# A graph network of two layers: set-up of the message pass placed in the stage before it, and two maxima over partitions taken by a transpose and DVE

## What was changed

Most of the set-up that stood at the head of the messages now stands at the end of the statistics block: the ones, zeros and casts and the first keys on DVE, the zeroing of the sums on ACT, the products of first targets on PE, and the first loads of edge attributes, targets and window rows on SP. The iota is made by POOL in the first stage, into the end of `sT`. The two reductions over the partitions on POOL are gone: each partition makes its own verdict on DVE, PE transposes the column into a row, and DVE takes the minimum of it.

```diff
@@ first stage, POOL
+                g.iota(iota_f, [[1, KW]], base=0, channel_multiplier=0,
+                       allow_small_or_imprecise_dtypes=True)
@@ statistics, POOL, after the gathers
-                g.wait_ge(viol_ok, 6)
-                g.partition_all_reduce(flag_f[:, 6:12], flag_f[:, 0:6], P, RMAX).then_inc(viol_all, 1)
@@ statistics, SP, after the stores
+                sp.wait_ge(cst_mm, 1)
+                sp.dma_start(rk[:, 0, :, :].rearrange("p s e -> p (s e)"),
+                             attr_rows[:, 0:HP * ES].unsqueeze(0).to_broadcast([PARTS, PARTS * KE, HP * ES])).then_inc(r_land[0], 16)
+                for k in range(2):
+                    base = sp.value_load(base_i[:, k:k + 1], min_val=0, max_val=N - 1)
+                    sp.dma_start(dstbc[C:P, k, :], a["dst_row"][:, k * ES:(k + 1) * ES].partition_broadcast(W)).then_inc(d_land[k], 16)
+                    sp.dma_start(wraw[C:P, k, :], b_tab[bass.ds(base, W), :]).then_inc(w_land[k], 16)
@@ statistics, PE, at its end
+                pe.wait_ge(viol_row, 1)
+                pe.transpose(bank[6][0:1, 0:P], flag_f[:, 1:2], ident[:, :]).then_inc(viol_tr, 1)
+                pe.wait_ge(e_relu.sem, e_relu.at(ITER * (EG // 2) + (SREST + 1) // 2 - 1))
+                for b in range(STREAMS):
+                    gs = d.early[b * NEB:(b + 1) * NEB]
+                    ins = pe.matmul(bank[b][:, 0:len(gs) * GT].rearrange("p (n j) -> p n j", j=GT), ones[0:1, :],
+                                    dst_e[0:1, gs[0]:gs[-1] + 1, :], start=True, stop=True)
+                ins.then_inc(n_first, 1)
@@ statistics, ACT, at its end
+                act.wait_ge(viol_row, 1)
+                for q in range(4):
+                    if q == 3:
+                        act.wait_ge(k_made, MB + 4)
+                    act.activation(sT[0:C + 1, q * NP // 4:(q + 1) * NP // 4],
+                                   ident[0:C + 1, P - 1:P].to_broadcast([C + 1, NP // 4]), ACT.Copy, scale=0.0).then_inc(zero_done, 1)
+                act.wait_ge(zero_done, 4)
@@ statistics, DVE, before the coefficients
+                dve.wait_ge(viol_ok, 6)
+                f_link(dve.tensor_tensor(flag_f[:, 6:12], flag_f[:, 0:6], limits[:, :], ALU.is_le))
+                dve.tensor_reduce(flag_f[:, 1:2], flag_f[:, 6:12], AX, ALU.min).then_inc(viol_row, 1)
@@ statistics, DVE, at its end
-                dve.wait_ge(viol_all, 1)
-                f_link(dve.tensor_tensor(flag_f[:, 6:12], flag_f[:, 6:12], limits[:, :], ALU.is_le))
-                f_link(dve.tensor_reduce(flag_f[:, 0:1], flag_f[:, 6:12], AX, ALU.min))
+                dve.wait_ge(viol_tr, 1)
+                f_link(dve.tensor_reduce(flag_f[0:1, 0:1], bank[6][0:1, 0:P], AX, ALU.min))
                 f_link(dve.tensor_copy(flag_i[:, :], flag_f[0:1, 0:1]))
+                for b in range(MB):
+                    dve.memset(mo[:, b, :, W + C:W + C + 1], 1.0).then_inc(k_made, 1)
+                dve.memset(acc[:, :, :], 0.0).then_inc(k_made, 1)
+                dve.memset(stage_rows.rearrange("p b (h s) -> p (b h) s", s=P // 2)[:, :, QS // 2:P // 2], 0.0).then_inc(k_made, 1)
+                dve.tensor_copy(iota_ke, iota_f).then_inc(k_made, 1)
+                dve.tensor_copy(iota_le, iota_p[:, :]).then_inc(k_made, 1)
+                dve.wait_ge(n_first, 1)
+                for b in range(STREAMS):
+                    gs = d.early[b * NEB:(b + 1) * NEB]
+                    dve.tensor_tensor(rel_e[:, b * NEB:b * NEB + len(gs), :], dst_e[:, gs[0]:gs[-1] + 1, :],
+                                      bank[b][:, 0:len(gs) * GT].rearrange("p (n j) -> p n j", j=GT), ALU.subtract).then_inc(k_made, 1)
+                dve.wait_ge(k_made, MB + 4 + STREAMS)
+                early_keys(dve, 0)
+                for place in range(PER_STEP):
+                    early_onehots(dve, 0, place)
@@ messages, loads on SP (load_targets and load_window alike; load_pair leaves out block 0)
-            if msgs.absent(i, k):
+            if msgs.absent(i, k) or MT * i + k < 2:
                 return
@@ messages, POOL, at its head
-                    g.iota(iota_e, [[1, KW]], base=0, channel_multiplier=0,
-                           allow_small_or_imprecise_dtypes=True).then_inc(n_iota, 1)
-                    for b in range(MB):
-                        g.memset(mo[:, b, :, W + C:W + C + 1], 1.0).then_inc(one_ok, 1)
-                    g.memset(stage[:, :, :, QS:P].rearrange("p b h s -> p (b h) s"), 0.0).then_inc(pad_ok, 1)
-                    g.memset(sT[0:C + 1, HALF:NP], 0.0).then_inc(m0, 1)
@@ messages, PE, after the burst
-                    for b in range(STREAMS):
-                        gs = d.early[b * NEB:(b + 1) * NEB]
-                        ins = pe.matmul(bank[8 - STREAMS + b][:, 0:len(gs) * GT].rearrange("p (n j) -> p n j", j=GT), ones[0:1, :],
-                                        dst_e[0:1, gs[0]:gs[-1] + 1, :], start=True, stop=True)
-                    ins.then_inc(n_first, 1)
-                    pe.wait_ge(n_rel, 2)
@@ messages, ACT, at its head
-                    act.activation(sT[0:C + 1, 0:HALF], ident[0:C + 1, P - 1:P].to_broadcast([C + 1, HALF]), ACT.Copy).then_inc(m0, 1)
@@ messages, DVE, at its head
-                    dve.memset(acc[:, :, :], 0.0).then_inc(acc0, 1)
-                    dve.wait_ge(acc0, 1)
-                    dve.wait_ge(n_iota, 1)
-                    dve.tensor_copy(iota_ke, iota_e).then_inc(n_rel, 1)
-                    ...
-                    early_keys(dve, 0)
-                    for place in range(PER_STEP):
-                        early_onehots(dve, 0, place)
@@ layer, DVE
-                dve.tensor_reduce(low_peak[:, 0:1], low_max[:, :], AX, ALU.max).then_inc(q_peak, 1)
+                link(dve.tensor_reduce(low_peak[:, 0:1], low_max[:, :], AX, ALU.max))
+                dve.tensor_scalar(low_peak[:, 1:2], low_peak[:, 0:1], COUNT_MAX, None, ALU.is_le).then_inc(q_peak, 1)
...
                 dve.tensor_scalar(col(TMP2), col(TMP2), 0.0, None, ALU.max).then_inc(q_row, 1)
+                dve.tensor_reduce(low_peak[0:1, 2:3], bank[7][0:1, P:2 * P], AX, ALU.min).then_inc(q_ok, 1)
+                dve.wait_ge(q_ok, 1)
+                dve.tensor_tensor(low_peak[0:1, 3:4], low_peak[0:1, 2:3], flag_f[0:1, 0:1], ALU.mult).then_inc(q_ok, 1)
...
                 layer.run(dve, step, 7)
-                dve.wait_ge(q_peaks, 1)
-                dve.tensor_scalar(low_peak[:, 2:3], low_peak[:, 1:2], COUNT_MAX, None, ALU.is_le).then_inc(q_ok, 1)
-                dve.wait_ge(q_ok, 1)
-                dve.tensor_tensor(low_peak[:, 3:4], low_peak[:, 2:3], flag_f[:, 0:1], ALU.mult).then_inc(q_ok, 1)
                 dve.wait_ge(q_ok, 2)
@@ layer, PE, at its head
+                pe.wait_ge(q_peak, 1)
+                pe.transpose(bank[7][0:1, P:2 * P], low_peak[:, 1:2], ident[:, :])
@@ layer, POOL, after its loads
-                g.wait_ge(q_peak, 1)
-                g.partition_all_reduce(low_peak[:, 1:2], low_peak[:, 0:1], P, RMAX).then_inc(q_peaks, 1)
```

More of the change, by code:

```diff
@@ L273, in gnn_kernel @@
         SH = S // 2
+        KW = (N // P + 1) * SLOT
+        iota_f = sT[:, NP - KW:NP]
         dst_tiles = a["dst_row"][:, 0:TD * TILE]
@@ L486, in gnn_kernel @@
         viol_ok = sem("viol_ok")
-        viol_all = sem("viol_all")
+        viol_row = sem("viol_row")
+        viol_tr = sem("viol_tr")
+        est_read = sem("est_read")
+        flags_read = sem("flags_read")
+        zero_done = sem("zero_done")
+        k_made = sem("k_made")
         f_v = sem("f_v")
@@ L505, in gnn_kernel @@
         NSTAT = -(-N // CH)
+        HP = 2
+        g_land = [sem(f"g_land{k}") for k in range(4)]
+        r_land = [sem(f"r_land{k}") for k in range(2)]
+        d_land = [sem(f"d_land{k}") for k in range(2)]
+        MT = 2 * SPILL
+        msgs = Turns(SV, MT)
+        wraw = x_flat[:, 2 * ES:2 * ES + 2 * C].rearrange("p (b c) -> p b c", b=2)
+        x_load = sem("x_load")
+        w_ok = signal("w_ok", 2)
+        w_land = [sem(f"w_land{k}") for k in range(2)]
+        r_mm = signal("r_mm", 4)
@@ new lines, in gnn_kernel @@
+        r_ok = signal("r_ok", 2)
+        ohT_ok = signal("ohT_ok", 4)
+        oh_ok = signal("oh_ok", 0)
+        m_mm = signal("m_mm", 2)
+        m_pre = signal("m_pre", 4)
+        m_ok = signal("m_ok", 2)
+        s_mm = signal("s_mm", 4)
+        s_add = signal("s_add", 2)
+        q_acc = sem("q_acc")
+        X1 = 2 * ES + 2 * C
+        msum = acc[0:C, 0:1, :].rearrange("p t c -> p (t c)")
+        HI = N // P + 1
+        HB = KW // 2
+        NE = d.NE
+        X2 = X1 + (NE * GT + 1) // 2
@@ new lines, in gnn_kernel @@
+        X3 = X2 + 2 * HI * P // 4
+        X5 = X3 + KW
+        rel_e = x_flat[:, X1:X2].bitcast(BF16)[:, 0:NE * GT].rearrange("p (n j) -> p n j", j=GT)
+        stage = x_flat[:, X2:X3].bitcast(F8).rearrange("p (b h s) -> p b h s", b=2, h=HI)
+        stage_rows = x_flat[:, X2:X3].bitcast(BF16).rearrange("p (b f) -> p b f", b=2)
```

(90 more changed lines are left out.)

## The computation

```python
def _L0_gnn_ref(x, edge_index, edge_attr, ...):
    node_feat = _mlp(x, W_node, b_node, g_node, beta_node)
    edge_feat = _mlp(edge_attr, W_edge, b_edge, g_edge, beta_edge)
    row, col = (edge_index[0], edge_index[1])
    message = jnp.concatenate([x[row], x[col], edge_feat], axis=1)
    message = _mlp(message, W_msg, b_msg, g_msg, beta_msg)   # relu, then normalised over all edges
    agg = jax.ops.segment_sum(message, col, num_segments=node_feat.shape[0])
    return agg + node_feat
...
def _L1_gnn_ref(x, W_gcn, W1, b1, W2, b2, edge_index):
    features = _gcn_conv(x, W_gcn, edge_index, n_nodes)
    update = jax.nn.relu(features @ W1 + b1) @ W2 + b2
    return x + update
...
h = jnp.maximum(_layernorm(x, axis=-1), 0.0)
x = x + _L0_gnn_ref(h, ...)
h = jnp.maximum(_layernorm(x, axis=-1), 0.0)
x = x + _L1_gnn_ref(h, ...)
```

## The kernel as it stood

| | us |
|---|---|
| median of 3 runs (5397.35 to 5403.83) | 5400.26 |
| the profiled execution's own time | 5406.46 |
| its span, first to last instruction | 5404.4 |

### Profiler output for the unedited kernel

The page is one execution under the profiler, slowest core; times in us unless marked ns, Lnnn a source line. Parts: engine busy times, 40 slices in busy tenths (PEclk is TensorE's granted clock), DMA queues, the critical chain, the costliest instruction groups (busy, mean ns, idle before and its releaser), DMA issues. The chain is left out here.

```text
span 5404.4 us, 121177 instructions
## 1 busy us (share of the span) xinstructions
PE 4482.3 (83%) x34828; PEld 3244.0 (60%) x34828; DVE 3672.8 (68%) x12821; ACT 3334.1 (62%) x7086; POOL 3855.4 (71%) x3988
## 2 busy tenths in 40 slices
PE   6787847888888888888888888888888798999998
PEld 5421115666666666666665665666666676888888
DVE  3699966777777776777777777777777664444444
ACT  3587855766666666666676676666666543444442
POOL 2777775777777777777777777777777645777772
PEclk7555557888888888888889888888888757999997
DMA  4754543444444444444444444444444414666664
GB/s 141 223 137 133 137 108 92 122 122 121 112 119 122 121 121 120 121 122 121 121 122 123 122 121 118 113 122 120 122 122 122 131 38 129 216 210 213 209 214 174
DMA packets 374047, 729.27 MB, mean 135 GB/s; under 512 B 155476, under 2 KB 228132, under 8 KB 360340
## 3 DMA queue, kind: packets, MB, share of 16 engines
q1 hardware_dynamic: 216732, 362.57, 20.5%
q0 software_dynamic: 123184, 169.03, 14.7%
q10 hardware_dynamic: 33480, 189.91, 9.7%
HBM read 502.83 MB, written 218.24 MB: 133 GB/s over the span
## 5 line engine op out<-in xcount | busy, mean ns | idle before, releaser
L1006 POOL DMA_INDIRECT gbuf<-a_tab,src_i x2672 | 2615.2, 979 | 847.4 <-issue 734.1
L1201 ACT ACTIVATE x_all<-psum 128x588 fp8e4<-128x588 f32 x2100 | 1454.5, 695 | 838.5 <-PE psum L1188 818.5
L1125 PE MATMUL psum<-mo 128*97 128x128 f32 x6448 | 1026.7, 308 | 7.2 <-DVE acc L1139 7.2
L1106 DVE TENSOR_TENSOR pre<-psum,gbuf 128x384 f32<-128x384 f32 x806 | 449.3, 557 | 843.1 <-issue 469.3
L1093 PE MATMUL psum<-rhs,lhs 128*128 128x96 f32 x6448 | 971.0, 301 | 0.0
L1125 PEld LDWEIGHTS psum<-mo 128*97 128x97 f32 x6448 | 836.7, 183 | 217.8 <-issue 210.5
L1093 PEld LDWEIGHTS psum<-rhs,lhs 128*128 128x128 f32 x6448 | 921.4, 219 | 63.7 <-issue 7.9
L1991 POOL DMA_INDIRECT sq<-t_tab,src_i x620 | 611.7, 987 | 188.9 <-issue 141.1
L1188 PE MATMUL psum<-sq,wide_rows 128*128 128x294 bf16 x2100 | 484.9, 318 | 313.9 <-DVE wide_rows L1177 306.2
L1188 PE MATMUL psum<-x_all,wide_rows 128*128 128x294 bf16 x2100 | 486.9, 319 | 298.3 <-DVE wide_rows L1177 292.1
L647 POOL DMA_INDIRECT gbuf<-a_tab,src_i x536 | 511.7, 955 | 226.0 <-issue 161.4
(11 more groups left out here) (259 smaller groups left out, 5982.1 us busy)
## 6 DMA issues: line engine op xcount, KB each, us to landing
adj_tab<-x_all ACTq DMA_DIRECT2D x100, 1568.0 KB
gbuf<-a_tab,src_i POOLq DMA_INDIRECT x3224
x_all<-dst_row SPq DMA_DIRECT2D x806, 64.0 KB
nf<-adj_tab SPq DMA_DIRECT2D x50, 896.0 KB
x_all<-adj_tab SPq DMA_DIRECT2D x50, 800.0 KB
gbuf<-adj_tab SPq DMA_DIRECT2D x50, 768.0 KB
x_all<-attr_parts SPq DMA_DIRECT2D x403, 72.0 KB
x_all<-attr_parts ACTq DMA_DIRECT2D x795, 36.0 KB
```

What stands on the lines that cost most here:

```text
L1006: g.indirect_dma_start(gbuf[:, k % 4, t, :], None, a_tab[:, :], bass.IndirectOffsetOnAxis(ap=src_i[:, first + t:first + t + 1], axis=0)).t ...
L1106: dve.tensor_tensor(pre[:, k % 2, :, :], ps_m(k), gbuf[:, k % 4, :, :], ALU.add).then_inc(m_pre.sem, 1)
L1125: ins = pe.matmul(ps_s(k), mo[:, k % MB, t, W:W + C + 1], mo[:, k % MB, t, 0:W + C], start=(t == 0), stop=(t == SUP - 1))
L1201: act.activation(stage[:, e % 2, :, j * SLOT:(j + 1) * SLOT].rearrange("p (b h) s -> p b h s", b=2), ps_e(n).rearrange("p b (h s) -> p b h ...
```

## A guess before measuring

The prediction took POOL to bound the end of the statistics and set-up the start of the messages. Its terms: 5400.3 - 18.4 (4.9 + 13.5) + 0.5 = 5382 us, range 5374 to 5394.

## Measured

About level: a run takes 0.36% less time than it did.

| | before | after |
|---|---|---|
| median, us | 5400.3 (5397.3 to 5403.83, 6 runs) | 5377.36 (5375.41 to 5388.76, 6 runs) |
| span of the profiled execution, us | 5404.4 | 5374.7 |
| ratio of the times, 95% interval | | 0.9964 [0.9953, 0.9974] |

The ratio is 19.4 us of 5400.3, by the interval 14 to 25 us. Timed again with other runs of the kernel before, the changed kernel gave 0.9964 [0.9950, 0.9977]. The two profiled executions lie 29.7 us apart, more than the times do: the one before took 5406.46 us, 6 us above its median.

The account below looks back on a forecast made before the run.

Parts of the forecast that it names:

- the end of the statistics is bound by POOL: End of the statistics: DVE finishes at about 763.6 us, POOL gathers until 809.7 us; ending at the last landing saves 4.9 us.
- the moved set-up costs nothing behind POOL's gathers: Tail of the statistics: roughly 25 us of moved work fits free into 46 us where DVE, ACT and PE idle.
- counting can begin where the burst ends: Head of the messages: with keys, zeros and first loads ready, the first count moves from 838.0 to 824.5 us, saving 13.5 us.
- in the layer POOL's maximum is off the path: Layer stage: replacing POOL's maximum gains nothing, since POOL's next work waits 6.88 us for DVE's mean anyway.
- the new check costs 0.5 us net: Layer stage: three short DVE operations near the head of DVE's chain, two fewer at its end, about +0.5 us.
- the shift lasts to the end: Messages: a steady pipeline whose first gather waits for the first sum, so the earlier start carries through to the end.
- A lower clock: Messages, 838 to 4304 us: lower granted clock could make steps 0.6% slower, losing 21 us, giving 5403 us; no separate chance.

## Looking back

### Why the prediction held, and which step of it failed

The main cause of the measured 19.4 us (14 to 25) is that set-up and a maximum over partitions left the path between the last gather of the statistics and the first count of the messages: 29.2 us before, 10.2 us after, 10.3 us in a second profile, so 19.0 us of the gain; the layer, by its marks, gave 1.4 to 2.1 us more. Each part was timed without the other: with only that maximum taken from POOL the kernel took 12 us less (7 to 17), with only the set-up moved and the layer's maximum still replaced 9 and 12 us less (4 to 15, 7 to 17).

- Forecast: the end of the statistics is bound by POOL, and 4.9 us of it, from the last gather's landing to the flag, leave the path. The mechanism is right, and the size is 5.9 us (11.18 to 5.30 us from last gather to burst). The landing had been put at 811.5 us, too late. In the kernel before, the busy share of the DMA engines, in tenths and in 40 slices of 0.2 us from 808 us, ends 0.7 us sooner, at 810.8 us:

```profile
DMA  8000048000007200000000000000000000000000
```

- Forecast: the moved set-up costs nothing behind POOL's gathers. This held: DVE's part ended at 773.9 us, the first loads had gone out by 794.0 us, and POOL's last gather ended at 807.6 us.
- Forecast: counting can begin where the burst ends, 13.5 us more. It measured 13.1 us (18.03 to 4.94). The forecast gave all of it to moved work, though. With only the maximum taken from POOL and the set-up left in place, 4.5 us of it went as well, since the iota (the index ramp that POOL writes and DVE then casts) no longer waited 6.9 us for a reconfigured POOL. That is why the two parts overlap: from last gather to first count the traces gave 10.5 us with the maximum alone replaced, 12.9 to 13.6 us with the set-up alone moved, and 19.0 us with both. The Trainium skill, in GPSIMD Engine Reference, section 2.1, says that the first call to a freshly loaded kernel of that engine pays some 6 us, unseen in the profile. The trace agrees in size, with 5.7 us ahead of this maximum and 6.9 us ahead of the iota behind it; ahead of the layer's maximum it was 8.7 us (4310.1 to 4318.80 us).
- Forecast: in the layer POOL's maximum is off the path, as its next work waits 6.88 us for DVE's mean anyway, and the new check costs 0.5 us net. This is the step that failed. The layer took 1.4 us less, and in every profile with the transpose there 204.2 to 204.8 us, against 206.2 to 206.7 with POOL's maximum. The row that misled held two subtractions under one idle time. The kernel before, timelines of POOL and DVE there:

```profile
4318.80 0.38 POOL L1904 PARTITION_ALL_REDUCE low_peak<-low_peak  x1 [9.02 <-issue]
...
4323.25 0.17 DVE L1614 TENSOR_SCALAR mean<-mean 128x4 f32<-128x4 f32 x1
...
4325.49 0.17 DVE L1614 TENSOR_SCALAR mean<-mean 128x4 f32<-128x4 f32 x1
```

The first mean was there at 4323.42 us, and POOL began at 4326.05, 6.87 us after its maximum ended: it was reconfiguring again, and the wait was put down to the mean that came last. The source view of that subtraction has the configuration, at the maximum's end:

```profile
L1630 POOLq MODIFY_POOL_CONFIG  x2: 83/83/83, 4319.1 to 4319.2; - x2
```

After the change POOL began 0.15 us behind the first mean:

```profile
4294.99 0.17 DVE L1607 TENSOR_SCALAR mean<-mean 128x4 f32<-128x4 f32 x1
4295.31 0.82 POOL L1623 TENSOR_TENSOR nf<-x_all,mean 128x384 f32<-128x384 f32 x1 [13.85 <-DVE mean L1607]
```

- Forecast: the shift lasts to the end. Nothing in the profiles of the changed kernel shows it given back: the long message pass took 3408.9 us before and 3406.5 and 3402.5 us after. A lower clock had been named as one way to lose it; what came was a higher clock in the first blocks, in one of two profiles of the changed kernel, worth 4.8 us there. Keeping the clock up in the kernel before, with 60 unused matmuls in PE's idle time, gave 5.3 us in its trace but no gain that the times show (ratio 0.9998 [0.9989, 1.0008]). So the clock is shown as the cause of faster first blocks in a trace, and not as part of the measured gain; without it the terms sum to 5.9 + 13.1 + 1.4 = 20.4 us, within the 14 to 25 us of the times.
- The total forecast, 5382 us, missed the measured 5377.36 us by 5 us. The end of the statistics makes 1.0 us of that and the layer 1.9 us, the start of counting takes 0.4 us back, and the other 2.5 us lie within what the runs scatter by. That the sum came near is in part because it does not depend on which of the two parts frees the start of counting.

What stays open: the set-up moved alone, with the layer's maximum replaced, should have gained some 15 us by its marks (some 13 at the head, 1.5 to 1.9 in the layer), and the times gave 9 and 12. Their intervals reach about that far, and the message pass alone differs by 11 us between profiles. Why the layer's maximum came 8.7 us behind its configuration, and the other 5.7 us, no run shows.

### What to carry to other kernels

A rare instruction of POOL between ordinary ones is priced by what stands on both sides of it: here a maximum of 0.4 us cost 5.7 us ahead of it and 6.9 us ahead of POOL's next ordinary work, where a transpose of one column (0.37 us on PE) and a DVE minimum (0.28 us) did the same. Not all of that price lay on the path: with the maximum replaced and the set-up left in place, 6.0 us went ahead of the burst and 4.5 us behind it. Set-up at the head of a stage is free in the tail of the stage before if one engine alone holds that tail; read how long the others idle there, and where their first work will then wait. When a trace shows a gain that the times don't, take a second profile of the same kernel before explaining it: the granted clock at the head and the long pass differed between executions by as much as the terms at issue.

### What the runs showed of the hardware that had not been expected

- POOL needed 6.9 us ahead of an iota (819.4 to 826.34 us) and 6.9 to 7.0 us ahead of a subtraction (4319.18 to 4326.05; 4306.83 to 4313.85 with only the first maximum replaced) after a maximum over partitions. With no such maximum ahead of it the same iota ran at the head of the messages, 0.55 us ahead of the burst's start. Gathers of POOL between the maximum and its next ordinary work showed no such wait: with only the set-up moved, the configuration stood behind the whole message pass, at 4288.2 us.
- DVE's cast of 128x588 from f32 to f16 took 6.57 and 6.30 us where POOL's memset of 5.5 us ran beside it, and 0.67 us beside POOL's gathers; in both slow cases it ended within 0.4 us of the memset's end. No run isolated this. The Trainium skill, in Advanced Engine Details and Errata, Mode Summary, says that DVE's second port to SBUF, the on-chip memory, is shared with GpSimd, so that GpSimd's instructions and those of DVE that use both ports block each other. The rows fit that, though no row shows whether the cast used both ports.
- The granted clock at the head of the messages was not the same in two executions of one kernel: 1.00 from the burst's end on (6.89 of 10.08 us of PE busy), or 0.50 again some 4 us after the burst's end, for over 10 us (3.70 of 4.85 us busy in the stretch in which it fell).
